# Recurrent gate and attention on eight cores: the order of work in a coupling chunk, in the last chunks, and of the projections under attention

### What does this kernel compute?

```python
xn = layernorm(x)
kqv = xn @ W_kqv.T                      # 16 heads of 64
score = q @ k.T / sqrt(1024) + slope[h] * (n - s)
s = softmax(score) @ v
gf = sigmoid(MLP3(mean over tokens of xn))
out = xn
for _ in range(3):                      # three cycles
    tf = sigmoid(gelu(gelu(gelu(out@w1+b1)@w2+b2)@w3+b3)@w4+b4)
    coupling = 0.1 + adaptive_range * (0.7*gf + 0.3*tf - 0.5) * 2
    out = out + coupling * twist(out)   # twist permutes and negates four blocks of 256
result = x + s * silu(out)
```

### Which lines change?

In a pass of the gate, DVE and ACT begin with the gate of chunk Dg (both twists, both tanh, the products) instead of spreading it over the pass; PE begins with layer 2 of cycle 3 ahead of layer 4 of cycle 1, and layer 2 of cycle 1 stands one `uv_unit` earlier; ACT evens out the order of its gelus, and gelu 2 of cycle 1 stands ahead of the first layer of cycle 3. The loop ends at chunk 14; the work of the last chunks (E11 to E15 are chunks 11 to 15) is written out statement by statement on each engine, with the projections 0 to 16 of the first pair between the layers. Its Q projections 1 to 7 (of 8) leave the gate and join the pieces under attention. These are now sorted by the round in which they are needed, and a credit that grows by the largest required rate replaces the minimum of one piece in each round. Where a round holds the products of two jobs, the pieces (or else the second scores) stand between the two. The K/V weights and the Q weights of a pair have separate buffers (two and five) and loads, the counters vPre and the tile c3t are split by cycle and by chunk parity. The hunks on buffers and semaphores are left out below.

```diff
@@ -67,11 +68,15 @@
                 self.groups += [(i, c, blocks) for blocks in mine]
                 self.last[(i, c)] = len(self.groups) - 1
         self.jno = {x: n for n, x in enumerate(self.jobs)}
-        self.units = []
-        for i in range(NP):
-            self.units += self.pair_units(i)
+
+        first, later = self.pair_units(0), []
+        self.n_early = len(first) - (NC - 1)
+        later += first[self.n_early:]
+        for i in range(1, NP):
+            later += self.pair_units(i)
+        later.sort(key=lambda u: (self.window(u)[1], u[1], "KVQ".index(u[0]), u[2]))
+        self.units = first[:self.n_early] + later
         self.uidx = {u: r for r, u in enumerate(self.units)}
-        self.n_early = len(self.pair_units(0))
         self.pe, self.dve = [], []
         self.build()
@@ -90,25 +95,32 @@
     def build(self):
         n = len(self.groups)
         pieces = [(u, q) for u in self.units[self.n_early:] for q in range(4)]
-        done = 0
+        done, credit = 0, 0.0
         for r in range((n + 1) // 2 + 2):
 
-            self.pe += [("S", g) for g in (2 * r, 2 * r + 1) if g < n]
-            for g in (2 * r - 3, 2 * r - 2):
-                if 0 <= g < n:
-                    self.pe.append(("AV", g))
-                    i, c, _ = self.groups[g]
-                    if self.last[(i, c)] == g:
-                        self.dve.append(("O", self.jno[(i, c)]))
-
-            rest = pieces[done:]
-            need = [(j + 1) / max(self.window(u)[1] - r, 1) for j, (u, q) in enumerate(rest)]
-            for _ in range(max(1, math.ceil(max(need, default=0) - 1e-6))):
-                if done < len(pieces) and self.window(pieces[done][0])[0] <= r:
-                    self.pe.append(("W",) + pieces[done])
-                    if pieces[done][1] == 3:
-                        self.dve.append(("W", pieces[done][0]))
-                    done += 1
+            credit += max(((j + 1) / max(self.window(u)[1] - 2 - r, 1)
+                           for j, (u, q) in enumerate(pieces[done:])), default=0)
+            scores = [("S", g) for g in (2 * r, 2 * r + 1) if g < n]
+            products = [g for g in (2 * r - 3, 2 * r - 2) if 0 <= g < n]
+
+            between = len(products) == 2 and self.groups[products[0]][:2] != self.groups[products[1]][:2]
+            work = []
+            while done < len(pieces) and credit >= (0.3 if between and not work else 1.0) - 1e-6 \
+                    and self.window(pieces[done][0])[0] <= r:
+                work.append(("W",) + pieces[done])
+                done += 1
+                credit -= 1.0
+            if not between:
+                self.pe += scores + [("AV", g) for g in products] + work
+            elif work:
+                self.pe += scores + [("AV", products[0])] + work + [("AV", products[1])]
+            else:
+                self.pe += scores[:1] + [("AV", products[0])] + scores[1:] + [("AV", products[1])]
+            for op in self.pe[len(self.pe) - len(scores) - len(products) - len(work):]:
+                if op[0] == "AV" and self.last[self.groups[op[1]][:2]] == op[1]:
+                    self.dve.append(("O", self.jno[self.groups[op[1]][:2]]))
+                if op[0] == "W" and op[2] == 3:
+                    self.dve.append(("W", op[1]))
         assert done == len(pieces)
 
...
             x.then_inc(tUV, 1)
 
-        def layer2(e, cyc):
+        def layer2(e, cyc, halves=(0, 1)):
             n = P_NO[(e, cyc)]
-            for i in range(2):
...
@@ -608,42 +632,90 @@
         TE.wait_ge(aT, NT)
 
 
-        for p in range(1, NE + 3):
+        for p in range(1, NE - 1):
             A, F, B, C, _ = runs(p)
             if A is not None:
                 uv_unit(A, 0, 0)
                 uv_unit(A, 0, 1)
-            early_projection(p, 0)
+            if C is not None:
+                layer2(C, 3)
             if F is not None:
                 layer4(F, 1)
-            if C is not None:
-                layer2(C, 3)
-            early_projection(p, 1)
             if B is not None:
                 layer2(B, 2)
             if C is not None:
                 layer3(C, 3)
             if A is not None:
                 uv_unit(A, 0, 2)
-            early_projection(p, 2)
             if C is not None:
                 layer4(C, 3)
             if B is not None:
                 layer3(B, 2)
             if A is not None:
                 uv_unit(A, 0, 3)
-            early_projection(p, 3)
             if B is not None:
                 layer4(B, 2)
             if A is not None:
                 uv_unit(A, 1, 0)
                 uv_unit(A, 1, 1)
+                layer2(A, 1)
                 uv_unit(A, 1, 2)
-                layer2(A, 1)
                 uv_unit(A, 1, 3)
                 layer3(A, 1)
-            for place in range(4, 8):
-                early_projection(p, place)
+
+
+        uv_unit(E15, 0, 0)
+        uv_unit(E15, 0, 1)
...
+        layer2(E14, 2, (0,))
+        layer4(E15, 1)
+        layer2(E14, 2, (1,))
+        uv_unit(E15, 1, 3)
+        layer3(E14, 2)
+        layer2(E13, 3, (0,))
+        layer4(E14, 2)
+        layer2(E13, 3, (1,))
+        project(0)
+        layer2(E15, 2)
+        layer3(E13, 3)
+        project(1)
+        layer3(E15, 2)
+        layer4(E13, 3)
+        project(2)
+        project(3)
+        layer4(E15, 2)
+        layer2(E14, 3)
+        project(4)
+        layer3(E14, 3)
+        project(5)
+        layer4(E14, 3)
+        project(6)
+        project(7)
+        project(8)
+        layer2(E15, 3)
+        project(9)
+        layer3(E15, 3)
+        project(10)
+        layer4(E15, 3)
+        project(11)
+        project(12)
+        project(13)
+        project(14)
+        project(15)
+        project(16)
 
...
@@ -651,7 +723,7 @@
                 g = op[1]
                 i, c, blocks = G[g]
                 if P.first[(i, c)] == g:
-                    TE.wait_ge(vU, (P.n_early if i == 0 else P.uidx[("Q", i, c // 2)] + 1))
+                    TE.wait_ge(vU, P.uidx[("Q", i, c // 2)] + 1)
...
@@ -818,56 +891,143 @@
                       bias=half_b[:, 1:2]).then_inc(aGF, 1)
 
 
-        for p in range(1, NE + 3):
+        for p in range(1, NE - 1):
             A, F, B, C, Dg = runs(p)
             early = F is not None and F < NEARLY
+            if Dg is not None:
+                tanh_y(2 * Dg)
+                tanh_y(2 * Dg + 1)
             if F is not None and not early:
                 gelu3(F, 1)
-                empty_v(F, 3)
-            if B is not None:
-                gelu_pre(B, 2, range(4, 8))
-            if Dg is not None:
-                tanh_y(2 * Dg)
             if C is not None:
                 gelu2(C, 3)
             if F is not None:
                 tanh_z(F, 1)
             if A is not None:
                 gelu_u(A, 0)
+            if F is not None and not early:
+                empty_v(F, 3)
             if B is not None:
                 gelu2(B, 2)
             if C is not None:
                 gelu3(C, 3)
-            if Dg is not None:
-                tanh_y(2 * Dg + 1)
-            if A is not None:
-                gelu_u(A, 1)
+            if F is not None:
+                gelu_pre(F, 2, (0,))
+            if A is not None:
+                gelu_u(A, 1, (2,))
+            if F is not None:
+                gelu_pre(F, 2, (1, 2))
             if C is not None:
                 tanh_z(C, 3)
             if B is not None:
                 gelu3(B, 2)
+            if F is not None:
+                gelu_pre(F, 2, (3,))
+            if A is not None:
+                gelu_u(A, 1, (3,))
+            if F is not None:
+                gelu_pre(F, 2, (4,))
+            if A is not None:
+                gelu_u(A, 2, (4,))
+            if B is not None:
                 tanh_z(B, 2)
             if F is not None:
-                gelu_pre(F, 2, range(0, 2))
-            if A is not None:
-                gelu_u(A, 2)
-                empty_v(A, 0)
-            if F is not None:
-                gelu_pre(F, 2, range(2, 4))
-            if A is not None:
+                gelu_pre(F, 2, (5,))
+            if A is not None:
+                gelu_u(A, 2, (5,))
                 gelu_u(A, 3)
             if C is not None and C < E_LAST:
                 scale_x(2 * C)
+            if A is not None:
+                empty_v(A, 0)
+                empty_v(A, 1)
+            if C is not None and C < E_LAST:
                 scale_x(2 * C + 1)
             if A is not None:
-                empty_v(A, 1)
+                gelu2(A, 1)
+            if F is not None:
+                gelu_pre(F, 2, (6,))
+            if B is not None:
+                gelu_pre(B, 3, range(4))
+            if A is not None:
                 empty_v(A, 2)
             if B is not None:
-                gelu_pre(B, 3, range(0, 2))
-            if A is not None:
-                gelu2(A, 1)
-            if B is not None:
```

(260 more changed lines are left out.)

105 lines of the change are left out of this document (62 added, 43 removed).

### What did one profiled run look like?

One profiled execution on the slowest core, in us unless ns is written; L12 is line 12 of the kernel. 1 busy time (PEld: TensorE's weight loads), 2 busy tenths in 40 slices (PEclk: granted clock), 3 DMA queues, 4 the chain that ended last, 5 costly groups with the idle time before them and its releaser, 6 DMA issues.

```text
span 1729.6 us, 49286 instructions; the slowest of 8 cores (1712.8 to 1729.6 us)
## 1 busy us (share of the span) xinstructions
PE 1443.4 (83%) x18231; PEld 993.1 (57%) x18394; DVE 783.4 (45%) x1607; ACT 1348.4 (78%) x2009; POOL 45.7 (3%) x96
## 2 busy tenths in 40 slices
PE   1886987888889978899899999999988888777776
PEld 1674876777777757466546645545545455444543
DVE  3774666566756776422222222222233223555445
ACT  1464766766676754699999999999999999767775
POOL 2330000000000000000000000000000000000000
PEclk9998998899989998999999999999999999976566
DMA  9632032111211121611121111021121111333333
GB/s 201 181 123 56 2 89 60 50 50 53 95 50 50 66 82 52 160 30 30 29 54 32 30 29 44 24 48 48 39 56 48 48 39 42 92 107 97 97 103 87
DMA packets 121237, 115.57 MB, mean 67 GB/s; under 512 B 8240, under 2 KB 106800, under 8 KB 120624
## 3 DMA queue, kind: packets, MB, share of 16 engines
q1 hardware_dynamic: 118848, 101.26, 19.4%
q0 software_dynamic: 2160, 11.14, 4.0%
HBM read 89.96 MB, written 33.55 MB: 71 GB/s over the span
## 4 chain that ended last, share of the span: by engine, by line
PE 67%; DVE 10%; issue 7%; DVEq 6%; DMA 5%; ACT 4%; SPq 0%; POOL 0%; ACTq 0%; POOLq 0%
PE PS L658 18%; PE PS L676 17%; PE PS L571 8%; PE PS L477 8%; PE PS L493 8%; PE PS L565 3%; DMA XF<-x 3%; DMA XT<-x 2%; PE PS L505 2%; DVE ACC L1141 2%; DVEq L1142 2%; DVE SST L1150 1%; DVE SST L1155 1%; DVEq L985 1%; DVEq L975 1%
## 5 line engine op out<-in xcount | busy, mean ns | idle before, releaser
L787 ACT ACTIVATE PB<-PS 128x1024 bf16<-128x1024 f32 (+2 forms) x1088 | 919.3, 989 | 90.9 <-PE PS L658 79.3
L676 PE MATMUL PS<-VB,PB 128*128 128x66 bf16 x7776 | 367.0, 200 | 103.8 <-DVE ACC L1141 103.7
L676 PEld LDWEIGHTS PS<-VB,PB 128*128 128x128 bf16 x7776 | 293.4, 101 | 235.8 <-issue 235.6
L658 PE MATMUL PS<-QT,KT 64*128 64x256 bf16 x3888 | 389.2, 288 | 17.8 <-ACT PB L787 2.2
L658 PEld LDWEIGHTS PS<-QT,KT 64*128 64x128 bf16 x3888 | 158.5, 97 | 249.9 <-issue 215.7
L477 PE MATMUL PS<-XB,W 128*128 128x256 bf16 x1536 | 226.3, 293 | 0.0
L571 PE MATMUL PS<-XB,WP 128*128 128x512 bf16 x637 | 196.1, 385 | 26.0 <-DVE KT L1038 9.3
L493 PE MATMUL PS<-H,W 128*128 128x256 bf16 x1536 | 181.1, 277 | 10.4 <-ACT H L713 9.7
L477 PEld LDWEIGHTS PS<-XB,W 128*128 128x128 bf16 x1536 | 159.8, 105 | 28.7
L493 PEld LDWEIGHTS PS<-H,W 128*128 128x128 bf16 x1536 | 151.3, 99 | 33.3 <-issue 13.9
L1038 DVE CAST QT<-PS 128x512 bf16<-128x512 f32 x64 | 44.1, 691 | 220.2 <-PE PS L571 220.0
(11 more groups left out here) (95 smaller groups left out, 1253.7 us busy)
## 6 DMA issues: line engine op xcount, KB each, us to landing
XT<-x SPq DMA_DIRECT2D x32, 512.0 KB, 5.2
XF<-x SPq DMA_DIRECT2D x32, 512.0 KB, 6.5
g_s<-TY SPq DMA_DIRECT2D x32, 512.0 KB, 3.6
GS<-g_s SPq DMA_DIRECT2D x128, 128.0 KB, 2.5
XS<-x SPq DMA_DIRECT2D x128, 128.0 KB, 2.5
out<-SST SPq DMA_DIRECT2D x128, 128.0 KB, 1.8
WP<-wp POOLq DMA_DIRECT2D x8, 768.0 KB, 7.6
W<-w POOLq DMA_DIRECT2D x1, 2048.0 KB, 17.4
```

The costliest lines, as they stand in the source:

```text
L658: x = TE.matmul(BANK[2 * (g % 3) + b % 2][:, (b // 2) * 256:(b // 2 + 1) * 256], KT[i][hh * 64:(hh + 1) * 64, (nt - KT0[i]) * 128:(nt - KT ...
L676: x = TE.matmul(BANK[6][:, (2 * hh + j) * VW:(2 * hh + j + 1) * VW], PB[g % NPB][:, col_of(b) + j * 128:col_of(b) + (j + 1) * 128], vbv[i] ...
L787: x = SE.activation(out=dst[:, k, t], in_=src[:, k, t], func=AF.Exp, bias=-MARGIN, scale=1.0 / 32.0)
```

### How long did it take before?

| | |
|---|---|
| time, median of 3 (lowest, highest) | 1722.3 us (1720.95, 1724.13) |
| time of the profiled execution | 1731.17 us |
| its span, slowest core | 1729.6 us |
| PE busy | 1443.4 us (83%) |
| ACT busy | 1348.4 us (78%) |
| DVE busy | 783.4 us (45%) |
| exp, L787, 1088 instructions | 919.3 us busy, 989 ns each |
| K and Q projection matmuls, L571, 637 instructions | 196.1 us busy, 385 ns each |
| V projection matmuls, L565, 1152 instructions | 87.1 us busy, 224 ns each |
| XF<-x load, issue to landing | 6.5 us |

### Faster or slower?

New time over old: 0.9469, so faster.

The changed kernel takes 1630.47 us (median of 4, 1628.43 to 1631.03); the kernel before, run on the same chips, 1721.62 us. The ratio is 0.9469, with a 95% interval of 0.9451 to 0.9487: 5.3% faster. In the profiled executions the slowest core's span fell from 1729.6 to 1628.9 us. On every core of the changed kernel the mean granted clock is 0.953 to 0.958, against 0.908 to 0.927. Some executions take a second, slower state in which the cores of one die show a lower granted clock; the times given here are of the faster one.

A forecast was written before the change was run, and what follows sets the result against it. Gate bound by PE waiting for gelu 2 behind a late load, mid-attention by ACT, last stage by PE and ACT waits at clock 0.61; 1722 - 30 (gate) - 15 (drain) - 22 (last stage) = 1655 us, range 1618 to 1697.

The forecast's parts named there:

- the gate at the head of the pass: In the gate's loop: starts the load early, so ACT's 28.1 us load wait and PE's 29.6 us gelu 2 wait nearly go.
- The loop's term: Gate's loop: 29.6 us idle in eight passes, about 45 in twelve; new gaps and clock 0.91 keep part; 30 us won.
- The other orders in the loop: In the gate's loop: gelu 2 moves ahead of most other work, counted within the 30 us gain.
- The drain: Between gate and attention, 640 to 700 us: better interleaving and seven Q projections moved out give about 15 us.
- The last stage: Last 280 us: some 112 Q pieces mostly hidden in waits, PE less often idle, clock above 0.61; 22 us won.
- Mid-attention: Middle of attention: ACT busy 246 of 250 us at clock 1.00, so where PE's projections stand hardly matters.
- The slower outcome that was feared: Last stage: clock stays 0.61, pieces add 86 us, about 60 hidden; gate's gaps merely move; about 1745 us, slower at 0.07.

### Why was the prediction right?

The forecast was 1655 us with 1618 to 1697; measured 1630.47 us against 1721.62. It counted three terms: 30 us from the gate's loop, 15 us from the drain (from the gate's last multiplication with w1 to the first attention score) and 22 us from the last attention stage, the one of short jobs. The direction and the main mechanism were right, the sizes were not: the trace shows -64, -30 and +2 us. That the sum still came within 25 us is in part luck, since the lost 22 us of the last stage stand against gains twice as large as forecast in the other two.

**Main cause, the gate at the head of the pass.** The forecast said that PE's idle time in the loop is layer 3 of cycle 1 waiting for gelu 2 (the gelu behind layer 2), that gelu 2 stands on ACT behind the scaling of x, and that the scaling waits for a load that can start only when the previous gate frees its buffer. That is what the runs show. The kernel before with only the gate's tanh, twists and products moved to the head of the pass took 1658.82 us, ratio 0.9623: 63 of the 91 us, with the loop at 382.6 instead of 438.1 us. In the changed kernel, putting the gate back in the loop cost 28 us. Moving only the scalings behind gelu 2 in the kernel before, with the load still late, gave 34 us (1687.60), so the blocked place on ACT accounts for 34 of the 56 us that the gate first gives in the loop. How the other 22 divide between the earlier load and DVE's new order, which changed with it, was not taken apart. The order of the list on ACT shows in one pass of the kernel before: gelu 2 starts at 478.4 us though its input was ready at 474.9, behind the scalings and the copies that are listed ahead of it. The Trainium skill, TensorE: Matmul & The Clock Gate, section "Architectural detail", says that ACT and DVE work as a strict first-in first-out queue; the trace agrees.

**The loop's term was half of what it gave.** The forecast took the idle time as about 45 us and let new gaps and a clock of 0.91 keep 15 of it; that step failed. The 45 came from 29.6 us in eight passes, carried over to twelve; they were seven waits, and the whole loop has eleven, 4.8 us each. The idle time in it was 52.3 us, and 46.3 of it went; no new gaps came. The clock gave instead of keeping: the time at half rate in the loop fell from 58.0 to 6.8 us, and PE's busy time from 385.1 to 368.5, another 16.6 us, although the loop holds 48 matmuls more (3472). Idle and busy together are the 63 us by which the loop shrank. The granted clock of the loop, a mean over stretches at 1.2 and at 2.4 GHz, rose from 0.93 to 0.99 (median of cores) as PE's pauses went. The Trainium skill, TensorE: Matmul & The Clock Gate, Part 1, says that the clock is held down by default and released by activity; the trace agrees in direction.

**The other orders in the loop.** Layer 2 and gelu 2 of cycle 1 moved forward were counted as part of the gain. With the gate early, putting both back changed nothing (1630.43 us). With the gate late, all the new orders together do matter: layer 3 waits 1.5 us a pass with them and 4.8 without, and the loop takes 402 instead of 438 us; which of them gives these 36 us was not tried. The causes overlap and don't add: gate first is worth 56 us in the old loop and 28 in the new.

**The drain.** Forecast 15 us, from better interleaving and from moving seven Q projections out; the trace shows 30.3. The term named two things and sized the first too low. The projections' 13.1 us left the drain, but 9.7 of them came back in attention: with all of them in the drain again the kernel took 3 us more. The other 17 us stayed. With the gate first alone the drain of the kernel before shrank by 8.0; the rest is the written-out order of the last chunks together with the other orders in a pass.

**The last stage.** Forecast 22 us won; it lasted 263.7 instead of 261.7 us. The projection pieces there went from 33 to 96 (forecast: some 112), the clock from 0.69 to 0.84, and on the slowest cores PE's wait for the emptied accumulator from 60.4 to 35.9 us. The forecast worked with a clock of 0.61 for the whole stage; that is the reading of 60 us of it. Waits of the last stage, before:

```profile
ACT PB L787 <- PE PS L658: 62.3, 65, 3.5
PE PS L676 <- DVE ACC L1141: 60.4, 52, 3.1
```

and after:

```profile
ACT PB L860 <- PE PS L730: 72.8, 65, 3.5
DVE ACC L1363 <- PE PS L748: 64.3, 17, 7.6
PEld PS L730 <- issue: 36.5, 77, 0.8
PE PS L748 <- DVE ACC L1363: 35.9, 47, 1.8
...
PE PS L596 <- DVE QT L1212: 25.9, 15, 2.7
```

The step that failed was that the pieces would be mostly hidden and PE less often idle. PE's idle time hardly moved (71.3 to 68.5 us): what the accumulator's wait lost, the pieces' own wait for their one bank to be emptied brought back (25.9 us), and ACT waited for scores 10 us longer. What did pay for the pieces was the clock: the time at half rate fell from 154.8 to 82.9 us, so that PE's busy time rose only from 190.8 to 196.6 us. The clock's gain was spent on the pieces, and nothing was left for the stage. With the credit raised so that only 26 pieces are left for this stage it took 254.5 us at a clock of 0.71, so 70 pieces cost 9.2 us there. By that figure, an estimate, the 63 pieces more than before cost some 8 us, and the rest of the new plan gave some 6 back.

**Mid-attention.** That it hardly matters where PE's projections stand while ACT is busy 246 of 250 us was wrong. The kernel with 70 more pieces in the first three stages took 1648 to 1651 us: the three stages grew by 28.7 us together. PE's busy time grew by 23 us there, where the clock was near full already, and shrank by only 10 us in the last stage, where the time at half rate went from 82.9 back to 151.7 us. So ACT at 98% busy does not mean that PE's share is free, and in this plan a piece was three times as dear in the middle (0.41 us against 0.13). It is no fixed price, since with 126 pieces in stage 1 that kernel was 7.6 us slower there than the kernel before with 127. The change itself left 35 pieces fewer in stages 1 to 3 than before (380 against 415), the Q projections of the drain included, and these became only 4.4 us shorter.

The slower outcome that was feared, a last stage at a clock of 0.61 that hides only 60 us of the pieces, did not come: its clock rose to 0.84.

### What carries over to other kernels?

Look for the instruction that waits for a load and ask what stands behind it on the same engine: here a wait of some 3.5 us on ACT, which was only 70% busy, cost PE 4.8 us a pass, and its clock fell after these pauses as well. Free the buffer earlier, by moving the last reader of it to the head of the pass, before reordering what comes after. When several reorderings shorten the same wait, measure each both added to the old kernel and taken from the new one; here the same edit was worth 56 us one way and 28 the other.

### What was not expected of the hardware?

The granted clock followed PE's single pauses and not their sum. In the loop it was 0.99 (median of cores) in four kernels in which PE was idle 6.0, 13.7, 28.4 and 35.4 us: the changed kernel, the kernel before with the gate first, the changed kernel with the gate late, and the kernel before with the scalings behind gelu 2. In all four, on every core, the loop has, near its start, one pause of 3.3 to 3.6 us and soon after it one of 2 us, and there the only stretch at half rate, 6.8 us; no later pause is over 1.7 us, and the clock stays full. In the kernel before, with 52.3 us idle and a clock of 0.93, PE paused 11 or 12 times for 3.1 to 6.5 us on each core, about once a pass. Of these 94 pauses on the eight cores 84 had a stretch at half rate, of 3.4 or 6.8 us, that began 2.0 to 5.4 us after the pause did. So the long waits cost clock besides the idle time, and the short ones of these loops did not. The same 3424 matmuls of the loop kept PE busy 385 us in the kernel before and 369 us in the one with only the gate first.

It was otherwise in the last attention stage of the kernel before: none of the waits shown on PE is over 3.1 us, and still the clock was 0.69. PE was busy 191 of 262 us in it, and at least 369 of 404 in the loops at 0.99. Why the clock was lower there was not tried.
